# Rounding the last gate pair of the second token half one slot later, behind the next exponentials

## The chip, the cores and the metric

The kernel runs on one core of a Trainium2 chip. The metric is the device time of one launch in microseconds (us); the number compared is the median over runs. Engines: PE (TensorE matmuls), DVE (VectorE), ACT (ScalarE), POOL (GpSimd), and SP, whose queue issues the DMAs.

## What is computed

One layer of a transformer on x of shape (8, 1024, 256): an attention with 8 heads whose similarity is made of products of sigmoids, then an FFN with integer weights, each followed by a residual and a layer norm.

```
paths = sigmoid(x @ Wp + bp)                      # 8 heads, depth 5
agree = pq * pk + (1 - pq) * (1 - pk)
sim   = cumprod(agree, -1).sum(-1) / 5            # causal mask, then softmax
x     = layernorm(x + (softmax(sim) @ V) @ Wo)
h     = silu(x @ wg.T) * (x @ wu.T)               # hidden 768, weights int / 127
x     = layernorm(x + h @ wd.T)
```

## The kernel before, in words

The kernel goes through the 8 batch elements one after the other. The attention of one element has 24 steps (`STEPS`): two token halves of 512 queries (c = 0, 1), two groups of four heads, and 128 keys at a time. Steps 8 to 15 belong to the second half and the first group; steps 12 to 15 lie on the diagonal and cover 512, 384, 256 and 128 query columns. A step is: **scores** on PE (four matmuls, two into each of the PSUM tiles slot0 and slot1, line 975), **exponentials** on ACT (one instruction per slot tile, line 575), on the diagonal a **mask** on POOL (line 498), a **running sum** of the probabilities on DVE (line 698), and **weigh** on PE (line 998), which stands two slots behind the scores of its step. The scores of a step wait until ACT has drained both slot tiles of the step before. The exponentials of step s wait for `slot_filled`, for the weighing of step s-3, and for the running sum of step s-3, because there are three `probs` buffers.

Between the steps, in "slots" of the same number, the table `BETWEEN` lists the other work, and every engine walks the same list `PLAN` in order and takes what is its own. In slot s the list stands behind the exponentials and the mask of step s and the running sum of step s-1, and ahead of the weighing of step s-2. The FFN of the element before is in there: its hidden units come in 6 blocks of 128 for each token half, 12 "gate pairs". A `gate_pair` is two matmul groups on PE (line 1035), a tanh on ACT (line 596) and two instructions on DVE (lines 796 and 804), which leave the hidden block in float32 in `hid`. `halves` then splits the block into two float16 parts: `hid_hi` on ACT (line 602, a rounding copy) and `hid_lo` on POOL (line 512, the difference). `down` on PE (line 1048, 24 matmuls, four for each hidden block) reads both, and waits before each block until `hid_lo_ready` has counted that block.

```
if e == 0 and a is hid_hi:
    pe.wait_ge(hid_lo_ready, GATES * b + M1 * c + m + 1)
```

Slot 14 holds `turn_x1(0, 0)` and the first `down` of the second half. `turn_x1` rounds the attention output x1 on ACT (line 591), takes its low part on DVE (`x1_low`, line 786), and has SP transpose both parts by DMA (line 416, x1T_hi and x1T_lo). The first gate matmul of the next FFN half, in slot 17, waits for both transposes. The `apply` of slot 12 is four DVE instructions (line 778) and writes that x1.

The work of this part of the table happens for the seven elements b = 1 to 7; the first element has a table of its own for slots 0 to 16.

Of the kernel before, what the change touches and what calls it, by code (L numbers as in the profile page):

```python
# [25 lines left out]
def seq_postln_kernel(nc, x, xT, Wp, bp, Wv, Wo, wgT, wuT, wdT, out):  # L26
# [36 lines left out]
    def gate_pair(d, n):  # L63
        return [("gate", d, n), ("tanh", d, n), ("up", d, n), ("hidden", d, n)]

    def halves(d, n):
        return [("hid_hi", d, n), ("hid_lo", d, n)]

    def turn_x1(d, c):
        return [("split_x1", d, c)]  # L70
# [10 lines left out]
    def project(d, c):  # L81
        return [(kind, d, c, s) for s in range(2) for kind in ("project", "residual")]

    def down(d, c, s):
        return [("down", d, c, s), ("ffn_residual", d, c, s)]

    def norm(ln, d, c):
        return [("stats", ln, d, c), ("rsqrt", ln, d, c)]
# [13 lines left out]
        9: gate_pair(-1, 9) + halves(-1, 8) + parts(1, 1),  # L102
        10: gate_pair(-1, 10) + halves(-1, 9),
        11: project(0, 0) + halves(-1, 10) + norm(0, 0, 0),
        12: gate_pair(-1, 11) + halves(-1, 11) + [("apply", 0, 0, 0), ("phi_store", 1, 0)],
        13: [("phi_store", 1, 1)],
        14: turn_x1(0, 0) + down(-1, 1, 0),
        15: [],
        16: down(-1, 1, 1) + norm(1, -1, 1),
# [1003 lines left out]
```

## Time and profile before

| what | value |
|---|---|
| median of 3 runs | 819.42 us (816.28 to 819.86) |
| profiled execution | 818.29 us |
| its span on the core | 816.6 us, granted clock 0.987 |
| PE busy | 762.2 us (93%) |
| DVE busy | 642.9 us (79%) |
| ACT busy | 471.8 us (58%) |
| POOL busy | 296.8 us (36%) |

The profiled execution stands 1.7 us above its own span and 1.1 us under the median. Busy shares are averages over stages; what one stage waits for is read from the timeline of that stage. Times in the rows are counted from the start of the span.

### The profile page before, as it was taken

The page shows a single profiled execution, that of the slowest core. Times are in us where ns is not written, and L with a number is a line of the kernel's source. Part 1 is how long each engine was busy: PE and PEld are TensorE (multiplying, and loading weights), DVE is VectorE, ACT ScalarE, POOL GpSimd, SP SyncE. Part 2 cuts the span into 40 slices and gives each one's busy share as a digit, 9 for nine tenths or more (in the row PEclk, how much of TensorE's full clock was granted, in tenths as well). Part 3 has the DMA queues.
Part 4 walks back from the last instruction along what each step waited for, and adds up shares of the span by engine and source line. Part 5 has one row for each costly group of instructions (what it writes and reads, how often), then busy time and mean ns, then how long its engine had stood idle before and what let it go on. Part 6 is the DMA issues. An engine that isn't in the chain of part 4 may idle for free.

```text
span 816.6 us, 13948 instructions
## 1 busy us (share of the span) xinstructions
PE 762.2 (93%) x5202; PEld 364.7 (45%) x5202; DVE 642.9 (79%) x1106; ACT 471.8 (58%) x779; POOL 296.8 (36%) x266
## 2 busy tenths in 40 slices
PE   6997999999998999989999999999999999799976
PEld 5552355343643445344554436434453434244353
DVE  2778876899769996798868997698877988569667
ACT  2655654757466674756547574666657574465522
POOL 0102251354324362252513543243622625234324
PEclk9999899999999999999999999999999999899999
DMA  6834755333743608435373327436181255401011
GB/s 232 201 125 100 184 106 155 100 73 61 165 127 97 130 20 200 98 84 117 93 191 81 94 59 168 130 91 130 38 194 41 78 117 116 117 2 26 26 27 53
DMA packets 111765, 86.73 MB, mean 106 GB/s; under 512 B 68176, under 2 KB 90960, under 8 KB 111696
## 3 DMA queue, kind: packets, MB, share of 16 engines
q1 hardware_dynamic: 111696, 85.81, 43.1%
q8 instruction: 43, 0.70, 0.4%
q14 instruction: 26, 0.21, 0.1%
HBM read 53.28 MB, written 16.78 MB: 86 GB/s over the span
## 4 chain that ended last, share of the span: by engine, by line
PE 68%; DVE 12%; issue 7%; ACT 5%; DMA 4%; SPq 2%; POOL 1%; DVEq 0%; POOLq 0%; ACTq 0%
PE misc L1035 13%; PE ctx_ps L998 12%; PE slot L975 12%; PE misc L1048 9%; PE misc L949 7%; PE misc L1021 7%; PE den_ps L1004 4%; ACT probs L575 2%; DVE bn L745 2%; SPq L431 2%; DVE work L796 2%; PE den_ps L1010 2%; DVE half_lo L666 1%; DMA xT_sb<-in_xT_dram 1%; DVE work L804 1%
## 5 line engine op out<-in xcount | busy, mean ns | idle before, releaser
L575 ACT ACTIVATE probs<-slot 128x1024 f32<-128x1024 f32 (+3 forms) x384 | 289.9, 808 | 207.7 <-PE slot L975 189.5
L498 POOL TENSOR_SCALAR_AFFINE_SELECT probs<-probs 128x512 f32<-128x512 f32 x128 | 129.0, 1010 | 201.6 <-ACT probs L575 201.6
L975 PE MATMUL slot<-query_stack,key_stack 128*128 128x512 f16 (+3 forms) x768 | 162.4, 332 | 20.0 <-ACT probs L575 19.6
L512 POOL TENSOR_TENSOR work<-work 128x512 f16<-128x512 f32 x96 | 119.8, 1248 | 163.3 <-ACT work L602 163.3
L998 PE MATMUL ctx_ps<-probs,vz_sb 128*32 128x512 f32 (+3 forms) x1536 | 165.0, 502 | 0.3 <-ACT ctx_raw L583 0.3
L1035 PE MATMUL misc<-x1T_hi,w_parts 128*128 128x512 f16 x356 | 137.2, 385 | 8.3 <-issue 5.4
L698 DVE TENSOR_TENSOR acc<-acc,probs 128x2048 f32<-128x2048 f32 (+3 forms) x76 | 134.8, 1774 | 5.0 <-POOL probs L498 4.2
L975 PEld LDWEIGHTS slot<-query_stack,key_stack 128*128 128x128 f16 x768 | 56.2, 98 | 183.1 <-issue 115.5
L1035 PE MATMUL misc<-x1T_lo,w_parts 128*128 128x512 f16 x356 | 137.2, 385 | 0.0
L796 DVE SCALAR_TENSOR_TENSOR work<-work,misc 128x512 f32<-128x512 f32 x89 | 60.7, 682 | 57.6 <-ACT work L596 57.3
L503 POOL TENSOR_TENSOR rstd<-var_eps,neg_half 128x4 f32<-128x4 f32 x31 | 47.4, 1530 | 138.4 <-DVE var_eps L750 114.9
L1048 PE MATMUL misc<-w_parts,work 128*128 128x256 bf16 x720 | 83.8, 273 | 1.2 <-POOL work L512 1.2
L602 ACT ACTIVATE work<-work 128x512 f16<-128x512 f32 x96 | 61.2, 638 | 27.1 <-DVE work L804 26.2
L1048 PEld LDWEIGHTS misc<-w_parts,work 128*128 128x128 f16 x720 | 69.7, 98 | 14.2 <-POOL work L512 1.5
L949 PE MATMUL misc<-wvp_sb,xT_sb 128*128 128x296 f32 (+1 forms) x256 | 73.1, 424 | 0.6 <-DMA xT_sb<-in_xT_dram 0.6
L778 DVE TENSOR_SCALAR x<-x,mv,rstd 128x256 f32<-128x256 f32 x124 | 63.3, 572 | 8.9 <-POOL rstd L503 8.9
L804 DVE SCALAR_TENSOR_TENSOR work<-work,hid_scale,misc 128x512 f32<-128x512 f32 x89 | 66.6, 748 | 3.7 <-PE misc L1035 0.4
L1004 PE MATMUL den_ps<-probs,ones 128*32 128x512 f32 (+3 forms) x672 | 65.9, 464 | 3.4 <-DVE den_turned L706 3.1
L596 ACT ACTIVATE work<-misc 128x512 f32<-128x512 f32 x89 | 53.8, 604 | 17.0 <-PE misc L1035 16.5
L1021 PE MATMUL misc<-wo_sb,ctxT 128*128 128x256 f32 x248 | 57.0, 383 | 4.6 <-DVE work L796 4.2
L1035 PEld LDWEIGHTS misc<-x1T_hi,w_parts 128*128 128x128 bf16 x356 | 35.1, 98 | 58.7 <-issue 14.4
L998 PEld LDWEIGHTS ctx_ps<-probs,vz_sb 128*32 128x32 f32 x1536 | 30.5, 108 | 66.6 <-issue 62.3
(77 smaller groups left out, 673.9 us busy)
## 6 DMA issues: line engine op xcount, KB each, us to landing
key_stack<-phi_dram SPq DMA_DIRECT2D x56, 256.0 KB, 6.0
query_stack<-phi_dram SPq DMA_DIRECT2D x56, 256.0 KB, 6.6
x_sb<-in_x_dram SPq DMA_DIRECT2D x8, 1024.0 KB, 5.7
out_dram<-x SPq DMA_DIRECT2D x15, 512.0 KB, 3.4
xT_sb<-in_xT_dram SPq DMA_DIRECT2D x7, 1024.0 KB, 4.9
phi_dram<-phi_hi SPq DMA_DIRECT2D x14, 256.0 KB, 2.3
phi_dram<-phi_lo SPq DMA_DIRECT2D x14, 256.0 KB, 2.6
key_stack<-phi_dram SPq DMA_DIRECT2D x16, 128.0 KB, 3.0
```

The costliest lines, as they stand in the source:

```text
L498: pool.affine_select(out=tile, in_=tile, compare_op=ALU.is_ge, fill=0.0, base=0, pattern=[[0, 4], [1, P]], channel_multiplier=-1).then_inc ...
L512: pool.tensor_tensor(hid_lo[:, n % M1, :], hid[:, n % HSLOTS, :], hid_hi[:, n % M1, :], ALU.subtract).then_inc(hid_lo_ready, 1)
L575: act.activation(probs[:, s % P_SLOTS, 2 * p:2 * p + 2, off:CH], slot[p][:, :, off:CH], ACT.Exp).then_inc(slot_drained[p], 1)
L698: dve.tensor_tensor(acc[:, :, off:CH], acc[:, :, off:CH], own, ALU.add).then_inc(summed, 1)
L796: dve.scalar_tensor_tensor(out=gated[:, n % 2, :], in0=tanh_g[:, n % 2, :], scalar=1.0, in1=misc[k][:, :], op0=ALU.add, op1=ALU.mult)\
L949: mm = pe.matmul(misc[k][:, 0:cols], xT_sb[:, d, t * P:(t + 1) * P], wvp_sb[:, d, 0:cols], start=(d == 0), stop=(d == KD - 1))
L975: mm = pe.matmul(slot[p][:, k, off:CH], key_stack[:, h, P * j:P * (j + 1)], query_stack[:, h, CH * c + off:CH * (c + 1)], start=True, stop ...
L998: mm = pe.matmul(ctx_ps[32 * k:32 * k + 32, off:CH], vz_sb[:, b % 2, j, 32 * h:32 * h + 32], probs[:, s % P_SLOTS, k, off:CH], start=first ...
L1004: mm = pe.matmul(den_ps[32 * k:32 * k + 32, off:CH], ones[:, :], probs[:, s % P_SLOTS, k, off:CH], start=first, stop=final)
L1021: mm = pe.matmul(misc[k][:, (t % 2) * D:(t % 2 + 1) * D], ctxT[:, g, t * P:(t + 1) * P], wo_sb[:, g, :], start=(g == 0), stop=(g == NG - 1))
L1035: mm = pe.matmul(misc[k][:, :], w_parts[:, w, e, d * F + m * P:d * F + (m + 1) * P], a[:, TC * c:TC * (c + 1), d, :], start=(at == 0), sto ...
L1048: mm = pe.matmul(misc[k][:, (t % 2) * D:(t % 2 + 1) * D], a[:, m, t * P:(t + 1) * P], w_parts[:, 2, e, m * D:(m + 1) * D], start=(at == 0 ...
```

## The change

The two steps of `halves(-1, 11)`, the split of the last gate pair of the second half, move from slot 12 to slot 13. They stand behind the exponentials and the mask of step 13 there, and behind the running sum of step 12 in the plan; no other entry changes its order relative to others on its engine.

```diff
-        12: gate_pair(-1, 11) + halves(-1, 11) + [("apply", 0, 0, 0), ("phi_store", 1, 0)],
-        13: [("phi_store", 1, 1)],
+        12: gate_pair(-1, 11) + [("apply", 0, 0, 0), ("phi_store", 1, 0)],
+        13: halves(-1, 11) + [("phi_store", 1, 1)],
```

The orders of PE, DVE and SP are unchanged. On ACT the place is that of slots 12 and 13 of element 1. L596 is the tanh of gate pair 11, L602 its `hid_hi`, the rows with 128x2x384 are the exponentials of step 13 and those with 128x2x256 the exponentials of step 14; what each waits for stands in brackets.

```order
 L575 ACTIVATE probs<-slot 128x1024 [waits slot1_filled]
 L596 ACTIVATE work<-misc 128x512 [waits misc1_filled]
-L602 ACTIVATE work<-work 128x512 [waits misc0_drained]
-L575 ACTIVATE probs<-slot 128x2x384 [waits slot0_filled,summed,pv_done]
-L575 ACTIVATE probs<-slot 128x2x384 [waits slot1_filled]
+L575 ACTIVATE probs<-slot 128x2x384 [waits slot0_filled,summed,pv_done]
+L575 ACTIVATE probs<-slot 128x2x384 [waits slot1_filled]
+L602 ACTIVATE work<-work 128x512 [waits misc0_drained]
 L575 ACTIVATE probs<-slot 128x2x256 [waits slot0_filled,summed,pv_done]
 L575 ACTIVATE probs<-slot 128x2x256 [waits slot1_filled]
```

The `hid_hi` of pair 11 and its wait for DVE now stand behind both exponentials of step 13. On POOL the same place reads as follows: L498 are the masks of steps 12, 13, 14 and 15, L512 is `hid_lo` of pair 11, L503 a layer norm's power.

```order
 L503 TENSOR_TENSOR rstd<-var_eps,neg_half 128x4 [waits var_ready]
-L498 AFFINE_SELECT probs<-probs 128x4x128 [waits slot1_drained,slot0_drained]
+L498 AFFINE_SELECT probs<-probs 128x4x128 [waits slot1_drained,slot0_drained] x2
 L512 TENSOR_TENSOR work<-work 128x512 [waits hid_hi_ready]
-L498 AFFINE_SELECT probs<-probs 128x4x128 [waits slot1_drained,slot0_drained] x3
+L498 AFFINE_SELECT probs<-probs 128x4x128 [waits slot1_drained,slot0_drained] x2
 L503 TENSOR_TENSOR rstd<-var_eps,neg_half 128x4 [waits var_ready]
```

The mask of step 13 now stands ahead of `hid_lo`, and two masks stand behind it where there were three.

## Rows read from the trace of the kernel before

**Rows 1.** The page: span, and busy time of each engine.
```profile
span 816.6 us, 13948 instructions
PE 762.2 (93%) x5202; PEld 364.7 (45%) x5202; DVE 642.9 (79%) x1106; ACT 471.8 (58%) x779; POOL 296.8 (36%) x266
```

**Rows 2.** Waits of PE, whole span: us in total, times, longest.
```profile
PE slot L975 <- ACT probs L575: 19.6, 22, 2.8
```

**Rows 3.** Timeline of PE, element 2, slots 13 to 17, and element 7: start, us.
```profile
263.16 0.82 PE L975 MATMUL slot<-query_stack,key_stack 128*128 128x384 f16 x4
...
266.22 0.39 PE L975 MATMUL slot<-query_stack,key_stack 128*128 128x256 f16 x2 [1.25 <-ACT probs L575]
266.92 0.39 PE L975 MATMUL slot<-query_stack,key_stack 128*128 128x256 f16 x2 [0.31 <-ACT probs L575]
267.15 2.78 PE L1048 MATMUL misc<-w_parts,work 128*128 128x256 bf16 x24
...
277.01 0.38 PE L1035 MATMUL misc<-x1T_hi,w_parts 128*128 128x512 f16 x1
...
739.03 0.39 PE L975 MATMUL slot<-query_stack,key_stack 128*128 128x256 f16 x2 [1.25 <-ACT probs L575]
```

**Rows 4.** Timeline of ACT, element 2, slots 12 to 14.
```profile
264.84 0.63 ACT L602 ACTIVATE work<-work 128x512 f16<-128x512 f32 x1 [2.22 <-DVE work L804]
265.38 0.79 ACT L575 ACTIVATE probs<-slot 128x768 f32<-128x768 f32 x1
266.07 0.80 ACT L575 ACTIVATE probs<-slot 128x768 f32<-128x768 f32 x1
266.76 0.60 ACT L575 ACTIVATE probs<-slot 128x512 f32<-128x512 f32 x1
```

**Rows 5.** Timeline, step 21: scores on PE, first exponential on ACT.
```profile
291.98 0.82 PE L975 MATMUL slot<-query_stack,key_stack 128*128 128x384 f16 x4
...
292.60 0.81 ACT L575 ACTIVATE probs<-slot 128x768 f32<-128x768 f32 x1 [0.64 <-PE slot L975]
```

**Rows 6.** Timeline of DVE, element 2, slots 12 to 14.
```profile
264.72 0.41 DVE L778 TENSOR_SCALAR x<-x,mv,rstd 128x256 f32<-128x256 f32 x1
...
265.69 1.25 DVE L778 TENSOR_SCALAR x<-x,mv,rstd 128x256 f32<-128x256 f32 x1
266.86 2.28 DVE L698 TENSOR_TENSOR acc<-acc,probs 128x2048 f32<-128x2048 f32 x1
269.66 2.16 DVE L698 TENSOR_TENSOR acc<-acc,probs 128x1536 f32<-128x1536 f32 x1 [0.53 <-POOL probs L498]
271.75 1.21 DVE L786 TENSOR_TENSOR x_lo<-x,x_hi 128x1024 f16<-128x1024 f32 x1
```

**Rows 7.** Timeline of POOL, element 2, slots 12 to 15.
```profile
265.55 1.23 POOL L512 TENSOR_TENSOR work<-work 128x512 f16<-128x512 f32 x1 [0.66 <-ACT work L602]
267.00 2.63 POOL L498 TENSOR_SCALAR_AFFINE_SELECT probs<-probs 128x512 f32<-128x512 f32 x1 [0.22 <-ACT probs L575]
272.05 1.40 POOL L498 TENSOR_SCALAR_AFFINE_SELECT probs<-probs 128x512 f32<-128x512 f32 x1 [1.84 <-ACT probs L575]
```

**Rows 8.** Timeline of POOL and DVE, slots 23 and 0: a mask, then a hid_lo.
```profile
204.64 1.62 POOL L498 TENSOR_SCALAR_AFFINE_SELECT probs<-probs 128x512 f32<-128x512 f32 x1
206.23 1.19 POOL L512 TENSOR_TENSOR work<-work 128x512 f16<-128x512 f32 x1
...
205.69 0.72 DVE L778 TENSOR_SCALAR x<-x,mv,rstd 128x256 f32<-128x256 f32 x1
206.33 1.24 DVE L778 TENSOR_SCALAR x<-x,mv,rstd 128x256 f32<-128x256 f32 x1
```

**Rows 9.** Timeline of SP's issues of x1T_lo, and a gate of slot 6 on PE.
```profile
229.87 1.33 SPq L416 DMA_TRANSPOSE x1T_lo<-x_lo  x1
272.99 1.23 SPq L416 DMA_TRANSPOSE x1T_lo<-x_lo  x1
745.80 1.23 SPq L416 DMA_TRANSPOSE x1T_lo<-x_lo  x1
...
233.09 0.38 PE L1035 MATMUL misc<-x1T_hi,w_parts 128*128 128x512 f16 x1
749.82 0.38 PE L1035 MATMUL misc<-x1T_hi,w_parts 128*128 128x512 f16 x1
```

## The prediction

> **What bounds the kernel now.** I read the page first: PE is busy for 762.2 of 816.6 us and DVE for 642.9 [rows 1], so a change pays if it removes idle time of PE and nothing else holds PE instead. The list of PE's waits comes next: its longest entry is scores that wait for exponentials, 19.6 us in 22 waits [rows 2]. The timeline then shows where the change touches that. In slot 14 the scores wait 1.25 us for the first exponential of step 13 and 0.31 us for the second [rows 3]. The same pair of waits stands in each of the elements 1 to 7 (the row of element 7 is shown), so 7 x 1.56 = 10.9 of the 19.6 us lie here.
>
> Why the exponentials are late is in ACT's timeline [rows 4]. `hid_hi` of pair 11 starts at 264.84 after ACT sat idle for 2.22 us, ended by DVE's line 804. The exponentials of step 13 follow at 265.38, although their scores began at 263.16 [rows 3]. In step 21, which has the same shape, the exponentials began 292.60 - 291.98 = 0.62 us after the scores, and ACT had been idle for that [rows 5]. So ACT could have begun step 13 at 263.16 + 0.62 = 263.78. It was free from 264.84 - 2.22 = 262.62, but stood at an instruction that waited for DVE.
>
> **What the change does, part by part.** No instruction is added or removed and no DMA moves: SP's order is as it was, and so is that of PE and DVE. The work moves behind two exponentials on ACT and behind one mask on POOL.
>
> *The gain at slot 14.* Exponentials of step 13: the first from 263.78 (0.80 us), the second 0.69 us behind it (266.07 - 265.38), so it ends at 263.78 + 0.69 + 0.80 = 265.27 where it ended at 266.87: 1.60 us earlier. PE is free at 266.22 - 1.25 = 264.97, when the first slot tile has been drained at 264.58; the second half of the scores follows the second exponential by 0.05 us (266.87 to 266.92 [rows 3, 4]), at 265.32. Slot 14's `down` then starts at 267.15 - 1.60 = 265.55. If nothing else held PE, that is 7 x 1.60 = 11.2 us.
>
> *The moved split on ACT and POOL.* `hid_hi` now runs from about 265.17 to 265.80; DVE's line 804 has delivered before 264.84, so it waits for nothing. Queued behind it are the exponentials of step 14, 0.60 us each [rows 4]; their second ends near 266.90 and the scores of step 15 come several us later, behind `down`. The mask of step 13 starts 0.13 us after the exponentials (266.87 to 267.00 [rows 4, 7]), at 265.40.
>
> *POOL against DVE.* Here the rows show an effect that sets the size of the result. The mask of step 13 starts at 267.00, while DVE's sum from 266.86 to 269.14 is running, and takes 2.63 us: it ends 0.49 us after the sum. The mask at 272.05 does it again: it ends at 273.45, 0.49 us after `x1_low` (272.96) [rows 6, 7]. In the other direction, the fourth `apply` takes 1.25 us instead of 0.41 us and ends at 266.94, 0.15 us after `hid_lo` (265.55 + 1.23 = 266.78). So whichever arrives second waits for the other. The Trainium skill (SBUF — State Buffer, "Who interferes with whom") says the same as a rule: VectorE instructions with two SBUF inputs or in a two-port mode and GpSimd share a port pair, the first to issue holds it for the whole instruction, and the other blocks fully. The trace agrees (0.49 and 0.15 us after the holder's end); what the rule would do against this change is the third rival.
>
> With those offsets the stretch is worked out again. The third `apply` is at 265.37 (three pitches from 264.72 to 265.69 are 0.32 us each), just ahead of the mask at 265.40. The mask ends 0.49 us behind it: 265.78 + 0.49 = 266.27. The fourth `apply` ends 0.15 later, 266.42. `hid_lo` is queued from 266.24, the sum of step 12 from about 266.34. In slot 23 the same sequence stands [rows 8]: a mask ended at 204.64 + 1.62 = 206.26, a `hid_lo` started at 206.23, an `apply` behind it at 206.33, and `hid_lo` went first, ending at 207.42, 1.01 us after the `apply` before it (206.41). So here `hid_lo` ends at 266.42 + 1.01 = 267.43. The sum ends 269.14 - 266.86 - 0.14 = 2.14 us later, at 269.57 instead of 269.14. The mask of step 14 finds POOL free at 267.43 and the sum already waiting, so it goes behind the sum and ends at 270.06; the sum of step 13 took until 269.66 + 2.16 = 271.82, 1.61 us after the mask that held it, and now ends at 271.67. The mask of step 15, 272.05 before, is ready 1.58 to 1.60 us earlier, near 270.46, and so goes ahead of `x1_low` now: it ends at 271.67 + 0.49 = 272.16, and `x1_low` 1.21 - 0.14 = 1.07 us later at 273.23. Before it was 272.96. So `x1_low` comes 0.27 us **later**, though PE is 1.60 us earlier.
>
> *The cover of `hid_lo`.* `down` wants block 5 after 20 of its 24 matmuls, 2.78 us in all, a pitch of 0.11 us: 265.55 + 2.2 = 267.73. `hid_lo` at 267.43 is 0.3 us ahead, so I cost the later split at nothing; if that cover is gone PE waits in `down`.
>
> *What is late next.* The gate of slot 17 waits for x1T_lo. It started at 277.01, and the transpose was issued at 272.99, directly behind `x1_low`; element 7 has the same distance, 749.82 - 745.80 = 4.02 us [rows 3, 9]. In slot 6 the distance is 233.09 - 229.87 = 3.22 us [rows 9], which I take as the shortest possible one. So the gate has 4.02 - 3.22 = 0.80 us to give, and less 0.27 us that `x1_low` is late: it can start 0.53 us earlier, not 1.60. PE will stand idle there for the other 1.07 us. All the work behind it follows PE, so each element keeps 0.53 us.
>
> **Sum.** 7 x 0.53 = 3.7 us. The profiled execution took 818.29 us around a span of 816.6, 1.1 us under the median of 819.42: by it the result is 814.6, by the median 815.7. I take the middle, 815.2 us.
>
> **The rivals.**
>
> *The whole gain passes.* If `x1_low` comes 0.8 us or more earlier, because POOL's masks hold DVE less than I think (DVE's own work from 264.72 to the end of `x1_low` is 4 x 0.32 + 2.28 + (1.61 + 0.14) + 1.21 = 6.5 us, which would end at 271.2), the gate no longer binds, and 819.42 - 11.2 = 808.2. For it: DVE loses 0.84, 0.53 and 0.41 us to POOL there now. Against it: the same three POOL instructions, and a fourth, stand before `x1_low` afterwards.
>
> *All is given back.* If `x1_low` ends 0.8 us later than before (one more mask ahead of the sum of step 12 costs about 0.6 us more than I count), the gate stays at 277.01 relative to the element and the time is 819.4. For it: nearly all of this window is already taken by DVE and POOL in turn.
>
> *`hid_lo` locked out: slower.* If the sum of step 12 goes ahead of `hid_lo` at 266.34 (decided by 0.1 us), `hid_lo` ends 266.42 + 2.2 + 1.02 = 269.6. Block 5 was taken at 267.15 + 2.2 = 269.35 before, so PE is 0.3 to 0.4 us later than before instead of 1.60 earlier: 7 x 0.35 = +2.5, or 821.9 us. It decides from the point where `hid_hi` ends later than about 266.3, half a microsecond later than I work out. The rule named above leads here if the arrival is turned round. Against it stands the sequence of [rows 8].
>
> *The change does not do what it says:* the exponentials of step 13 wait for something else (the weighing of step 10, the running sum of step 10). Both are over before 263.4 by PE's and DVE's order, so I give it little; the time would be 819.
>
> **How the numbers follow.** Forecast (part of the gain, the gate of slot 17 as the new wait) 0.62, whole gain 0.12, all given back or no effect 0.16, locked out 0.10. Within the forecast the offsets of POOL and DVE may be off by 0.4 us per element, so 0.15 to 0.95 us kept, and 812 to 818.5 us. The range for 8 in 10 reaches from half of the way to the whole gain, 810, to 820, part of the way to the locked-out case. About 0.5% (4.1 us, near 815.3) is what a measurement of this kernel tells from no change; the forecast's centre lies on that line, so its 0.62 is divided: faster 0.34 + 0.12 = 0.46, same 0.28 + 0.16 + 0.03 = 0.47, slower 0.07.
>
> **What would show it.** In the changed profile the 1.25 and 0.31 us waits of slot 14 are gone and the first exponential of step 13 starts 0.62 us behind its scores; the gate of slot 17 shows a wait of about 1 us for x1T_lo in each of seven elements; `x1_low` ends about 10 us after the scores of step 13 began (9.8 before); the last four matmuls of `down` do not wait. It is wrong if PE waits in `down` for `hid_lo`, if the gate of slot 17 shows no wait, or if `x1_low` moves by more than 0.4 us.

## Result, and the profile after

The changed kernel takes 813.69 us (median of 7 runs, 812.69 to 814.37) against 818.37 us of the kernel before on the same chip (7 runs, 815.7 to 822.3). The ratio is 0.9956, 95% interval 0.9939 to 0.9974: 3.6 us less, between 2.1 and 5.0. The two medians lie 4.7 us apart, inside that interval; the ratio is the figure used below. A second comparison (run f below) gave 0.9950, interval 0.9930 to 0.9969.

The page of the changed kernel has nearly the same busy times of PE and ACT, POOL 12.7 us less and DVE 4.3 us more (among others, the mask of step 13 takes 0.64 us where it took 2.63, and `x1_low` 1.65 where it took 1.21), and a span 4.1 us shorter.

```profile
span 812.5 us, 13948 instructions
PE 762.8 (94%) x5202; PEld 363.8 (45%) x5202; DVE 647.2 (80%) x1106; ACT 472.5 (58%) x779; POOL 284.1 (35%) x266
```

PE's waits over the span, in us, times and longest: the line of [rows 2] has gone from 19.6 us in 22 waits to 8.2 in 7, and another has grown, the gate matmuls (line 1035) with no releaser named (`issue` stands where the profile shows nothing that the engine waited for). Kernel before, then the changed kernel:

```profile
PE misc L1035 <- issue: 5.4, 4, 2.6
```

```profile
PE misc L1035 <- issue: 10.4, 12, 2.5
PE slot L975 <- ACT probs L575: 8.2, 7, 2.7
```

PE and ACT, timeline of element 2, slots 13 to 17, answering to [rows 3, 4]:

```profile
262.53 0.82 PE L975 MATMUL slot<-query_stack,key_stack 128*128 128x384 f16 x4
...
264.29 0.82 PE L975 MATMUL slot<-query_stack,key_stack 128*128 128x256 f16 x4
264.95 2.78 PE L1048 MATMUL misc<-w_parts,work 128*128 128x256 bf16 x24
...
275.98 0.38 PE L1035 MATMUL misc<-x1T_hi,w_parts 128*128 128x512 f16 x1 [0.89 <-issue]
...
263.15 0.81 ACT L575 ACTIVATE probs<-slot 128x768 f32<-128x768 f32 x1 [1.16 <-PE slot L975]
264.55 0.63 ACT L602 ACTIVATE work<-work 128x512 f16<-128x512 f32 x1
```

The exponentials of step 13 start 263.15 - 262.53 = 0.62 us after their scores (2.22 before), and now it is ACT that waits for PE. The scores of step 14 have no wait in front of them. Then 0.89 us of idle PE stand at the gate of slot 17. What it waits for is read from SP, DVE and POOL, answering to [rows 6, 7, 9]; the last line is the landing of that one transpose, from its issue:

```profile
272.84 1.23 SPq L416 DMA_TRANSPOSE x1T_lo<-x_lo  x1
...
264.75 0.83 DVE L778 TENSOR_SCALAR x<-x,mv,rstd 128x256 f32<-128x256 f32 x1
...
265.50 1.24 DVE L778 TENSOR_SCALAR x<-x,mv,rstd 128x256 f32<-128x256 f32 x1
266.66 2.72 DVE L698 TENSOR_TENSOR acc<-acc,probs 128x2048 f32<-128x2048 f32 x1
269.48 1.76 DVE L698 TENSOR_TENSOR acc<-acc,probs 128x1536 f32<-128x1536 f32 x1
271.16 1.65 DVE L786 TENSOR_TENSOR x_lo<-x,x_hi 128x1024 f16<-128x1024 f32 x1
...
264.79 0.64 POOL L498 TENSOR_SCALAR_AFFINE_SELECT probs<-probs 128x512 f32<-128x512 f32 x1 [0.52 <-ACT probs L575]
265.39 1.19 POOL L512 TENSOR_TENSOR work<-work 128x512 f16<-128x512 f32 x1
266.55 0.69 POOL L498 TENSOR_SCALAR_AFFINE_SELECT probs<-probs 128x512 f32<-128x512 f32 x1
270.25 1.49 POOL L498 TENSOR_SCALAR_AFFINE_SELECT probs<-probs 128x512 f32<-128x512 f32 x1 [3.01 <-ACT probs L575]
DMA to landing us min/median/max: 3.1/3.1/3.1
```

The transpose is issued at 272.84 and lands 3.1 us later, at 275.94; the gate starts at 275.98. So the wait that is printed without a releaser is that for x1T_lo. `x1_low` ends at 272.81, 10.28 us after the scores of step 13; before it was 9.80 (272.96 - 263.16). PE arrived 1.6 us earlier at a place where the data came 0.47 us later (differences are taken before rounding, so their last digit can differ from that of the lines). Of the 1.58 us won in slot 14 (the second half of its scores starts 2.19 us after those of step 13, 3.77 before) 0.40 us are left at the gate: 275.98 - 262.53 = 13.45 against 277.01 - 263.16 = 13.85. Over the elements 1 to 7 it is 0.25 to 0.42 us, 2.6 us in all. Where the rest of the 4.1 us between the two profiles lies is told under run f.

### The profile page after: what moved, and what is told of

Same layout as the page of the kernel before. It is cut to its first block, busy times and chain, and to the rows that moved or that the text cites. A ratio compares the mean times of both kernels' runs of the same rounds, so it can differ in the third digit from the quotient of the medians.

```text
span 812.5 us, 13948 instructions
## 1 busy us (share of the span) xinstructions
PE 762.8 (94%) x5202; PEld 363.8 (45%) x5202; DVE 647.2 (80%) x1106; ACT 472.5 (58%) x779; POOL 284.1 (35%) x266
## 4 chain that ended last, share of the span: by engine, by line
PE 66%; DVE 15%; issue 7%; ACT 4%; DMA 4%; SPq 3%; POOL 1%; DVEq 0%; POOLq 0%; ACTq 0%
PE misc L1035 15%; PE slot L975 12%; PE ctx_ps L998 11%; PE misc L1048 7%; PE misc L949 7%; PE misc L1021 7%; PE den_ps L1004 4%; DVE x L778 3%; DVE acc L698 3%; DVE bn L745 2%; PE den_ps L1010 2%; ACT probs L575 2%; DVE work L796 2%; DVE half_lo L666 1%; DMA xT_sb<-in_xT_dram 1%
## 5 line engine op out<-in xcount | busy, mean ns | idle before, releaser
L498 POOL TENSOR_SCALAR_AFFINE_SELECT probs<-probs 128x512 f32<-128x512 f32 x128 | 117.0, 914 | 210.4 <-ACT probs L575 210.4
L512 POOL TENSOR_TENSOR work<-work 128x512 f16<-128x512 f32 x96 | 119.7, 1247 | 152.8 <-ACT work L602 152.8
L1035 PE MATMUL misc<-x1T_hi,w_parts 128*128 128x512 f16 x356 | 136.9, 384 | 13.3 <-issue 10.4
L1035 PE MATMUL misc<-x1T_lo,w_parts 128*128 128x512 f16 x356 | 136.7, 384 | 0.0
L503 POOL TENSOR_TENSOR rstd<-var_eps,neg_half 128x4 f32<-128x4 f32 x31 | 47.5, 1532 | 147.9 <-DVE var_eps L750 124.4
L778 DVE TENSOR_SCALAR x<-x,mv,rstd 128x256 f32<-128x256 f32 x124 | 66.5, 597 | 8.9 <-POOL rstd L503 8.9
L602 ACT ACTIVATE work<-work 128x512 f16<-128x512 f32 x96 | 61.3, 638 | 12.1 <-DVE work L804 11.4
L1035 PEld LDWEIGHTS misc<-x1T_hi,w_parts 128*128 128x128 bf16 x356 | 35.0, 98 | 66.2 <-issue 22.6
L596 ACT ACTIVATE work<-misc 128x512 f32<-128x512 f32 x89 | 53.6, 603 | 18.8 <-PE misc L1035 18.3
```

The costliest lines, as they stand in the source:

```text
L498: pool.affine_select(out=tile, in_=tile, compare_op=ALU.is_ge, fill=0.0, base=0, pattern=[[0, 4], [1, P]], channel_multiplier=-1).then_inc ...
L512: pool.tensor_tensor(hid_lo[:, n % M1, :], hid[:, n % HSLOTS, :], hid_hi[:, n % M1, :], ALU.subtract).then_inc(hid_lo_ready, 1)
L778: dve.tensor_scalar(row, row, mv[:, t, 0:1], rstd[:, t:t + 1], ALU.subtract, ALU.mult).then_inc(ln_done, 1)
L1035: mm = pe.matmul(misc[k][:, :], w_parts[:, w, e, d * F + m * P:d * F + (m + 1) * P], a[:, TC * c:TC * (c + 1), d, :], start=(at == 0), sto ...
```

## The experiments

Distances below are from the start of the scores of step 13 of element 2, read from the timeline of each run as in the section above. The kernel before has 13.85 us to the gate, the changed kernel 13.45. The medians of the kernel before beside these runs were 817.35 us (a to d) and 817.31 us (f to k).

| run | median us | ratio to before, 95% interval | `x1_low` ends | gate starts | idle time of PE at the gate |
|---|---|---|---|---|---|
| a x1_low first | 807.99 | 0.9882 (0.9863 to 0.9901) | 7.97 | 12.59 | none |
| b mask 15 waits | 810.64 | 0.9919 (0.9900 to 0.9938) | 9.83 | 13.02 | 0.47 |
| c hid_hi alone | 817.59 | 1.0003 (0.9993 to 1.0013) | 10.07 | 13.89 | none |
| d hid_lo alone | 822.10 | 1.0054 (1.0035 to 1.0072) | 9.95 | 14.50 | none |
| f changed again | 813.00 | 0.9950 (0.9930 to 0.9969) | 10.27 | 13.42 | 0.87 |
| g x1_low first, change undone | 816.83 | 0.9995 (0.9979 to 1.0012) | 7.55 | 13.85 | none |
| h c, and the sum waits | 815.88 | 0.9974 (0.9958 to 0.9990) | 10.36 | 13.54 | 1.11 |
| k a, and mask 15 waits | 808.04 | 0.9882 (0.9860 to 0.9905) | 7.98 | 12.40 | none |

**a. `x1_low` ahead of the sum of step 13.** In the plan `x1_low` becomes a step of its own; on DVE lines 786 and 698 change places, nothing else moves. Of the edit the two table entries are shown.

```diff
-        13: halves(-1, 11) + [("phi_store", 1, 1)],
-        14: turn_x1(0, 0) + down(-1, 1, 0),
+        13: halves(-1, 11) + [("phi_store", 1, 1), ("x1_low", 0, 0)],
+        14: [("split_x1", 0, 0)] + down(-1, 1, 0),
```

> The changed kernel, with the DVE step x1_low (line 786) placed ahead of the running sum of step 13 instead of behind it; nothing else differs. Theory 1 (what is left of the gain is set by x1_low, which sets the landing of x1T_lo, which the gate of slot 17 waits for): x1_low ends about 8.0 us after the scores of step 13 began instead of 10.28, the transpose lands 2 us earlier, the 0.89 us idle time of PE before the gate goes, less some 0.2 us for the scores of step 17, which now wait for the later sum: the gate at about 12.6 us instead of 13.45, so 7 x 0.85 = 6 us less than the changed kernel, about 808 us, ratio to the kernel before 0.988. Rival (the gate of slot 17 is held by something else: a PSUM buffer still to be drained, or a fixed delay in the queue): the idle time stays, the time is that of the changed kernel, ratio 0.9956.

PE, DVE and SP of that run, element 2 (the scores of step 13 start at 261.09):

```profile
272.60 1.24 PE L975 MATMUL slot<-query_stack,key_stack 128*128 128x512 f16 x4
273.68 0.38 PE L1035 MATMUL misc<-x1T_hi,w_parts 128*128 128x512 f16 x1
...
267.85 1.21 DVE L786 TENSOR_TENSOR x_lo<-x,x_hi 128x1024 f16<-128x1024 f32 x1
268.98 2.18 DVE L698 TENSOR_TENSOR acc<-acc,probs 128x1536 f32<-128x1536 f32 x1
...
269.08 1.23 SPq L416 DMA_TRANSPOSE x1T_lo<-x_lo  x1
```

The transpose is issued 7.99 us after the scores of step 13 instead of 10.31, the gate follows the scores of step 17 without idle time, and the time falls to 808 us. So the gate was held by x1T_lo and by nothing else, and of the 1.58 us won in slot 14 the gate now keeps 1.26 (12.59 against 13.85): most of the gain that the change did not deliver was there to be had.

**b. The mask of step 15 behind `x1_low`.** One more wait on POOL (the lines below it are two further down in this run, L788 for L786 and L1037 for L1035; runs h and k shift in the same way below their own wait).

```diff
+                if i == 15:
+                    pool.wait_ge(x1_lo_ready, NC * b + 1)
```

> The changed kernel, with one more wait on POOL: the mask of step 15 waits until x1_low has ended. Theory 1a (x1_low is late because that mask is ahead of it and DVE must wait for POOL): x1_low takes 1.21 us instead of 1.65, ends 0.44 us earlier, and the gate of slot 17 starts 0.44 us earlier in each of the seven elements: 3.1 us less than the changed kernel, about 810.6, ratio to the kernel before 0.992. Rival (POOL and DVE do not hold each other, x1_low is long for another reason): x1_low stays at 1.65 us and the time is that of the changed kernel or, by the later mask, a little more, ratio 0.9956 to 0.998.

```profile
269.35 1.22 DVE L788 TENSOR_TENSOR x_lo<-x,x_hi 128x1024 f16<-128x1024 f32 x1
...
270.72 0.64 POOL L500 TENSOR_SCALAR_AFFINE_SELECT probs<-probs 128x512 f32<-128x512 f32 x1 [5.30 <-DVE x_lo L788]
...
273.75 0.38 PE L1037 MATMUL misc<-x1T_hi,w_parts 128*128 128x512 f16 x1 [0.47 <-issue]
```

`x1_low` takes 1.22 us and the mask 0.64, where they took 1.65 and 1.49 beside each other; the gate comes 0.43 us earlier, as expected. A wait that makes POOL later makes the kernel faster than the changed one, by 2.9 us at the gates and 2.5 to 3 us by the ratios, since POOL's mask was not urgent and DVE's instruction was.

**c. `hid_hi` alone.** POOL keeps its order, `hid_lo` ahead of the mask of step 13.

```diff
-        12: gate_pair(-1, 11) + halves(-1, 11) + [("apply", 0, 0, 0), ("phi_store", 1, 0)],
-        13: [("phi_store", 1, 1)],
+        12: gate_pair(-1, 11) + [("hid_lo", -1, 11)] + [("apply", 0, 0, 0), ("phi_store", 1, 0)],
+        13: [("hid_hi", -1, 11), ("phi_store", 1, 1)],
```

> Only the rounding on ACT (hid_hi) moves behind the exponentials of step 13; POOL keeps its order, hid_lo ahead of the mask of step 13. Theory 1 (the gain comes from ACT alone, its size from the time POOL takes from DVE before x1_low, whatever the order): exponentials of step 13 at 0.62 us, x1_low at about 10.3 us after the scores of step 13 began, the gate at 13.4 to 13.5, time as the changed kernel, ratio 0.9956 within 0.002. Rival (the order on POOL matters by itself: with fewer masks ahead of the sum of step 12, x1_low is earlier): the gate 0.2 to 0.4 us earlier, 1.4 to 2.8 us less than the changed kernel, ratio 0.992 to 0.994.

Neither was met. The profiled execution took 821.76 us, 4.2 above the median of its runs; the distances are the same in all seven elements. POOL, DVE and PE of element 2 (scores of step 13 at 266.39), and PE's wait over the span:

```profile
269.12 3.42 POOL L512 TENSOR_TENSOR work<-work 128x512 f16<-128x512 f32 x1 [1.00 <-ACT work L602]
...
269.25 2.28 DVE L698 TENSOR_TENSOR acc<-acc,probs 128x2048 f32<-128x2048 f32 x1
...
268.80 2.35 PE L1048 MATMUL misc<-w_parts,work 128*128 128x256 bf16 x20
272.59 0.61 PE L1048 MATMUL misc<-w_parts,work 128*128 128x256 bf16 x4 [1.45 <-POOL work L512]
...
PE misc L1048 <- POOL work L512: 11.3, 8, 1.5
```

This is the prediction's third rival at work. `hid_lo` takes 3.42 us and ends 1.01 us after the sum of step 12; `down` stands after its twentieth matmul for 1.45 us. The early exponentials are there (0.62 us), but the 1.6 us are spent in `down`, and the gate is 0.04 us later than before (the rival put it at 0.3 to 0.4). So ACT's part of the change is worth nothing without POOL's. In the changed kernel the mask of step 13 is ahead, holds the third `apply` for 0.4 us (0.83 instead of 0.41 us), and with it the sum of step 12, so that `hid_lo` gets in between.

**h. The same, and the sum of step 12 waits for `hid_lo`.** It takes the sum out of the race by one wait on DVE.

```diff
+                if i == 12 and b >= 1:
+                    dve.wait_ge(hid_lo_ready, GATES * b)
```

> Only hid_hi moved on ACT, as in the run c_hi_alone, where hid_lo took 3.42 us and PE waited 1.6 us in down; in addition DVE's running sum of step 12 waits until hid_lo of pair 11 has ended. Theory 1 (the sum of step 12 held hid_lo out, and down waited for it): hid_lo takes about 1.2 us, down does not wait, the gate of slot 17 is at 13.4 to 13.6 us, ratio 0.995 to 0.997, as the changed kernel. Rival (the time of c_hi_alone came from something else, and one more wait costs DVE time): down still waits or the gate stays at 13.9 us, ratio 1.000 or more.

```profile
265.42 1.23 POOL L512 TENSOR_TENSOR work<-work 128x512 f16<-128x512 f32 x1 [1.00 <-ACT work L602]
...
276.23 0.38 PE L1037 MATMUL misc<-x1T_hi,w_parts 128*128 128x512 f16 x1 [1.11 <-issue]
```

`hid_lo` starts at the same place as in c, 2.73 us after the scores of step 13, and takes 1.23 us; `down` runs through, and the gate is back at 13.54 with a wait for x1T_lo. The gate's gain is 1.9 us over the seven elements, and the ratio, 0.9974, a little above what was expected, goes with that. That the sum held `hid_lo` out in c is shown by this.

**d. `hid_lo` alone.** ACT keeps its order, POOL takes that of the changed kernel.

```diff
-        12: gate_pair(-1, 11) + halves(-1, 11) + [("apply", 0, 0, 0), ("phi_store", 1, 0)],
-        13: [("phi_store", 1, 1)],
+        12: gate_pair(-1, 11) + [("hid_hi", -1, 11)] + [("apply", 0, 0, 0), ("phi_store", 1, 0)],
+        13: [("hid_lo", -1, 11), ("phi_store", 1, 1)],
```

> Only the low part on POOL (hid_lo) moves, behind the mask of step 13; ACT keeps the order of the kernel before, hid_hi ahead of the exponentials. Theory 1: the exponentials stay late (2.22 us after the scores), so there is no gain, and hid_lo, now behind a mask that waits for the sum of step 12, ends about 6.8 us after the scores of step 13 began; down wants it at about 6.2: PE waits 0.5 to 0.8 us in down, and the time is 3.5 to 5.5 us above the kernel before, ratio 1.004 to 1.007. Rival (hid_lo is ahead of the sum here too, or its lateness is hidden): no wait in down, ratio 1.000.

```profile
265.86 0.39 PE L975 MATMUL slot<-query_stack,key_stack 128*128 128x256 f16 x2 [1.25 <-ACT probs L575]
...
269.61 0.61 PE L1048 MATMUL misc<-w_parts,work 128*128 128x256 bf16 x4 [0.47 <-POOL work L512]
...
268.40 1.15 POOL L512 TENSOR_TENSOR work<-work 128x512 f16<-128x512 f32 x1
```

The waits of slot 14 are as before, `down` waits as well (its last four matmuls start 0.64 us later than without the wait), the gate is 0.65 us later than before, and 7 x 0.65 = 4.5 us is the measured 4.4. Neither part pays alone, and one of them costs; together they gain 3.6 us by the ratio.

**g. `x1_low` first, with pair 11 split in slot 12 as before.** The plan step of a, put into the kernel before.

> The kernel before (pair 11 split in slot 12), with x1_low placed ahead of the running sum of step 13. Theory 1 (the two are links of one stretch: x1_low binds only once the exponentials of step 13 are early): x1T_lo lands 1 to 2 us earlier, but PE is not there, so the gate stays at 13.85 us and the ratio is 1.000 within 0.002. Rival (an early x1_low is a gain by itself, and the change contributed little to the 0.988 of both together): gate earlier by 0.5 us or more, ratio 0.996 or less.

```profile
269.46 1.23 SPq L416 DMA_TRANSPOSE x1T_lo<-x_lo  x1
...
275.73 0.38 PE L1035 MATMUL misc<-x1T_hi,w_parts 128*128 128x512 f16 x1
```

The transpose is 6.3 us ahead of the gate, where 3.2 are enough, and nothing is won: PE was the later of the two. So a's 1.2% is not the sum of its two halves: 0.05% (within the interval of no change) for the early `x1_low`, 0.44% for the change, 1.18% for both.

**k. Run a, and the mask of step 15 behind the sum of step 13.**

```diff
+                if i == 15:
+                    pool.wait_ge(summed, len(ADDS) * b + ADDS.index(13) + 1)
```

> As a_x1low_first (the change, and x1_low ahead of the sum of step 13), and the mask of step 15 waits until the sum of step 13 has ended, since it held that sum by 0.43 us and the exponentials of step 16 came 0.08 us behind the sum. Theory 1: the sum of step 13 takes 1.75 us instead of 2.18, the exponentials of step 16 begin 0.4 us earlier, the scores of step 17 wait less, and the gate is at about 12.3 us instead of 12.59: 7 x 0.3 = 2 us less than a_x1low_first, ratio to the kernel before 0.985 to 0.987. Rival (the scores of step 17 are held by something else): gate at 12.59, ratio 0.988.

```profile
267.06 1.75 DVE L700 TENSOR_TENSOR acc<-acc,probs 128x1536 f32<-128x1536 f32 x1
...
270.68 1.04 PE L977 MATMUL slot<-query_stack,key_stack 128*128 128x512 f16 x4
271.55 0.38 PE L1037 MATMUL misc<-x1T_hi,w_parts 128*128 128x512 f16 x1
```

The sum takes 1.75 us as expected, the scores of step 17 no longer wait (1.04 us instead of 1.24), and the gate is at 12.40. That is 0.19 us per element, 1.3 us in all, less than the 0.3 us per element expected, and the median does not show it: 808.04 against 807.99. Both versions beat the changed kernel by 5 to 6 us; between them no difference is shown.

**f. The changed kernel again.**

> The changed kernel once more, on the same chip and beside the same runs of the kernel before as the next three. Ratio 0.9956 within 0.002; the gate of slot 17 at 13.45 us after the scores of step 13 in each of the seven elements, 0.40 us earlier than before, so that 2.6 to 2.8 us of the difference come from there and any rest from places that the change does not touch.

The gate is at 13.41 to 13.61 us in the seven elements, 2.6 us earlier in sum, as in the first profile, and the ratio is 0.9950. So the place that the change touches gives 2.6 us, near the low edge of both intervals. Most of the rest of the difference between two profiles lies in places that come out one of two ways in kernels with the change and without it.

The first is in slots 9 to 11. From an element's first scores to the scores of step 13 it takes either about 57.6 or about 58.7 us among the elements 1 to 6. The profile of the kernel before has three elements at 58.7, those of the changed kernel two and one, and at least one occurs in the profile of every run here. In the long ones SP's issue of the transposes of the next element's features takes longer, DVE waits 1.10 us for them, and the matmuls of the softmax denominators (line 1004) wait for DVE. From the kernel before, a long and a short element (3 and 4):

```profile
337.28 3.90 SPq L431 DMA_TRANSPOSE phi_hi<-half_hi  x2
432.94 2.51 SPq L431 DMA_TRANSPOSE phi_hi<-half_hi  x2
...
347.77 1.06 PE L1004 MATMUL den_ps<-probs,ones 128*32 128x512 f32 x8 [1.11 <-DVE den_turned L706]
442.45 1.06 PE L1004 MATMUL den_ps<-probs,ones 128*32 128x512 f32 x8
```

The second is behind the last element's gate of slot 17. From there to the end it takes 66.75 us in the profile of the kernel before and 65.45 and 65.46 in those of the changed kernel; but run g, without the change, has 65.54, and run k, with it, 67.22. In the kernel before, the `down` ahead of the next gate (line 1035) takes 2.78 us, that gate waits 2.57 us, and then PE's granted clock is at the lower of its two levels (0.51 from 792 to 795 us), where those matmuls take 0.63 us instead of 0.38. In the changed kernel the lower level comes earlier, after a wait of 2.21 us of PE (0.53 from 783.5 to 786): the same `down` takes 4.03 us, and the wait behind it is only 0.89. The kernel before has the earlier wait too, 2.20 us, and keeps the upper level there.

So the 4.1 us between the first two profiles are 2.6 at the gates, about 1 from one long element fewer, 1.3 from the end, less 0.9 that the first element and its start give back. What sets either of the two-valued places was not tried.

## Why the prediction was right, and where it was not

*The gain at slot 14* came as worked out: exponentials at 0.62 us, the second half of the scores of step 14 at 2.19 us where 2.16 was predicted, 1.58 us gained against 1.60.

*The moved split on ACT* was as predicted: `hid_hi` starts 2.02 us after the scores of step 13 and waits for nothing.

*The new wait* was named rightly: the gate of slot 17, for x1T_lo, 0.87 to 1.05 us in each of seven elements (about 1 us predicted). Runs a and g show that it is this wait and that it binds only once the exponentials are early.

*The term that was mis-sized* is `x1_low`: 0.27 us later by the prediction, 0.47 us measured. Two orders between POOL and DVE were taken the wrong way round. The prediction let the third `apply` go ahead of the mask of step 13; the mask held it (0.83 us). And it put the mask of step 14 behind the sum of step 12; the mask started at 266.55, the sum at 266.66 and took 2.72 us. So the sum ended 6.84 us after the scores of step 13 instead of 6.41, and although the sum of step 13 was then held by no mask (1.76 us), `x1_low` came 0.2 us later than forecast. The mask of step 15 ahead of `x1_low` was right, and run b prices it at 0.43 us. The prediction named a move of `x1_low` by more than 0.4 us as a sign of being wrong; at 0.47 us that sign was met, though the wait and its place were the predicted ones.

*The sum.* A second term was off the other way: the shortest distance from the issue of the transpose to the gate was taken as 3.22 us, from one row; the gates that waited have 3.13 to 3.31, mostly 3.15. So the gate had 0.87 us to give instead of 0.80, and less 0.47 instead of 0.27 it keeps 0.40 us instead of 0.53: in sum, with the elements where the transpose landed later, 2.6 instead of 3.7 us. That the ratio gives 3.6 us, so near to 3.7, is in part luck: 1 us of it is not at the change's place, though the interval (2.1 to 5.0) holds both figures. The time, 813.69, lies in the range, 1.5 us below the forecast; the base, 819.42 from three runs, came out 1.05 us lower over seven.

*The rivals.* "The whole gain passes" was refused by the profile, and run a shows what most of it needs: `x1_low` ahead of one more instruction of DVE (807.99 us, where this rival put 808.2). "Locked out" did not happen in the changed kernel, but the point from which it was to decide was wrong. The prediction said that `hid_hi` would have to be half a microsecond later. In run c `hid_lo` starts 2.73 us after the scores of step 13, 0.13 us earlier than in the changed kernel (2.86), and is locked out all the same. `hid_hi` ended there no later than in the changed kernel (2.64 and 2.65 us). What keeps `hid_lo` safe is the mask ahead of it, which holds DVE, and the prediction had counted that mask as a cost alone. "All is given back" needed `x1_low` 0.8 us later; it was 0.47. That the change would do nothing was refused by the exponentials at 0.62 us.

## What to carry to other kernels

Before a stall is taken out, look for the next thing on the waiting engine's path that has less slack than the stall is long: here it had 0.8 us against 1.6, and it became later itself. Where two engines hold each other, write down the order in which their instructions arrive, and see which of them is urgent: a wait that makes the other one late can be a gain (runs b and h). A move that touches two engines should be tried in both halves, since here one half gives nothing, the other costs 4 us, and the two together gain 3.6 by the ratio, 2.6 of them at the place itself.

## What the runs showed of the hardware

The order in which two instructions start does not always tell which of POOL and DVE goes first. In the kernel before, `hid_lo` started 0.14 us ahead of the fourth `apply` and went first [rows 6, 7]. In run c it started 0.13 us ahead of the sum, with an `apply` still running in both cases, and the sum went first: 2.28 us as if alone, while `hid_lo` ended 1.01 us after it. The Trainium skill (SBUF — State Buffer, "Who interferes with whom") says that issue order, not the shape of the instruction, decides who blocks. If a start in the profile is the issue, that holds in the kernel before and not in run c, where the measurement decides. Two pairs of the changed kernel, in the lines of the section on the result, narrow what is left. `hid_lo` started 0.11 us ahead of the fourth `apply` (265.39 and 265.50) and went first, so the short lead alone does not explain run c. The mask of step 14 started 0.11 us ahead of the sum of step 12 (266.55 and 266.66), with an `apply` still running, and went first too, so the sum, with its two inputs in SBUF, does not always win. Only `hid_lo` against that sum went the other way, in all seven elements of run c; what decides there was not tried and stays open.
